# A decoder block: in the cross attention's steps, ScalarE takes this step's exponential ahead of the high part of the step behind it

## What was changed

In a step of the attention ScalarE first takes the exponential of step k, and then copies the high part of step k-1. Before, the copy came first. Waits and counts of the semaphores stay as they are, and no other engine's list changes.

```diff
                 elif kind == "scores":
                     k = arg[0]
-                    if k:
-                        high_part(act, b, k - 1)
                     rows = KT2[k % NT2][1]
                     act.wait_ge(s_made.sem, s_made.at(b, k + 1))
                     act.wait_ge(p_lo.sem, p_lo.at(b, k - 1))
                     act.activation(pf[0:rows, k % 2, :], ps_s[0:rows, :], ACT.Exp, scale=SCALE_B).then_inc(exp_done.sem, 1)
+                    if k:
+                        high_part(act, b, k - 1)
                 elif kind == "split":
                     high_part(act, b, arg[0])
```

## The computation

```python
x = _layernorm(x + _L0_attn_ref(x, L0_attn_w_qkv, L0_attn_w_o), axis=-1)
x = _layernorm(x + _L0_xattn_ref(x, ctx_4096, L0_xattn_Wq, L0_xattn_Wk, L0_xattn_Wv, L0_xattn_Wo), axis=-1)
x = _layernorm(x + _L0_ffn_ref(x, L0_ffn_lora_A, L0_ffn_lora_B, L0_ffn_W, L0_ffn_bias, L0_ffn_lora_weights), axis=-1)
...
# _L0_xattn_ref: 16 query heads, 4 key heads, head size 96; keys are 1601 context rows and 256 own rows
hidden = jnp.concatenate([context, latents], axis=1)
q = (latents @ Wq.T).reshape(b, q_len, H, HD)
k = (hidden @ Wk.T).reshape(b, s_len, KV, HD)
v = (hidden @ Wv.T).reshape(b, s_len, KV, HD)
...
scores = jnp.einsum('bkgqd,bksd->bkgqs', q, k) * scale
attn = jax.nn.softmax(scores.astype(jnp.float32), axis=-1).astype(q.dtype)
out = jnp.einsum('bkgqs,bksd->bkgqd', attn, v)
```

## Where the time went without the edit

| what | value |
|---|---|
| median of 3 runs | 1853.06 us (1852.13 to 1855.85) |
| profiled execution, its own time | 1856.05 us |
| its span in the trace | 1854.3 us |
| granted TensorE clock, mean | 0.995 |
| PE busy | 1802.3 us (97%) |
| DVE busy | 1236.0 us (67%) |
| ACT busy | 1153.7 us (62%) |
| exponential (L1485) x240 | 245.8 us busy, 127.1 us idle before it, 122.3 of these for PE's scores |
| high part (L1105) x240 | 254.4 us busy, 22.3 us idle before it, 16.3 of these for PE's values |
| low part (L1111) x240 | 308.1 us busy, 121.2 us idle before it, 120.7 of these for the high part |
| start of one exponential to that of the next, with one maxima unit between | 3.02 us (1338.50 to 1341.52 us of the timeline) |
| PE busy in 1316 to 1489 us, 58 steps of one batch | 171.14 of 173.00 us |

### Profiler output for the unedited kernel

How to read it: one execution, slowest core, us unless ns; L and a number is a source line. 1 busy time by engine, 2 the same in 40 slices (tenths; PEclk the granted TensorE clock), 3 DMA queues, 4 the chain that set the end, 5 groups by cost and what they waited for, 6 DMA issues and landing times.

```text
span 1854.3 us, 33965 instructions
## 1 busy us (share of the span) xinstructions
PE 1802.3 (97%) x12264; PEld 1536.0 (83%) x12264; DVE 1236.0 (67%) x2225; ACT 1153.7 (62%) x2000; POOL 731.6 (39%) x760
## 2 busy tenths in 40 slices
PE   7999999999999999899999999999999999999998
PEld 5888888888888788888878888879888788887776
DVE  5766666666666821578865678856788656788555
ACT  5766657666666642357785377774577854778621
POOL 5667758677685541302212112204022230115531
PEclk8999999999999999999999999999999999999999
DMA  5111102110120235410102301104011024200220
GB/s 177 30 29 30 46 11 57 28 28 28 28 57 12 80 146 195 124 32 21 34 27 68 89 5 33 34 24 123 21 28 33 25 66 128 96 16 10 89 94 29
DMA packets 69843, 103.36 MB, mean 56 GB/s; under 512 B 10325, under 2 KB 48597, under 8 KB 68953
## 3 DMA queue, kind: packets, MB, share of 16 engines
q1 hardware_dynamic: 69720, 101.69, 18.2%
HBM read 69.58 MB, written 20.99 MB: 49 GB/s over the span
## 4 chain that ended last, share of the span: by engine, by line
PE 52%; DVE 3%; ACT 3%; issue 2%; SPq 1%; DMA 0%; POOL 0%; ACTq 0%; DVEq 0%; POOLq 0%
PE b_o_ps L1355 16%; PE b_s L1331 14%; PE b_m L1298 4%; PE b_s L1267 3%; PE b_m L1378 3%; PE b_o_ps L1271 3%; PE b_s L1271 2%; PE b_o_ps L1267 2%; DVE b_mx L1579 1%; PE b_m L1290 1%; PE b_o_ps L1402 1%; ACT b_pf L1485 1%; ACT b_pr L1105 1%; ACT b_q L1474 0%; DVE b_kx L1565 0%
## 5 line engine op out<-in xcount | busy, mean ns | idle before, releaser
L1355 PE MATMUL b_o_ps<-b_pr,b_v 64*97 64x512 f32 x2880 | 411.2, 392 | 0.9
L1111 DVE TENSOR_TENSOR b_pr<-b_pf,b_pr 128x1024 fp32r<-128x1024 f32 (+1 forms) x240 | 308.1, 1284 | 121.2 <-ACT b_pr L1105 120.7
L1331 PE MATMUL b_s<-b_q,b_kx 64*128 64x512 f32 (+2 forms) x2400 | 330.8, 396 | 8.6 <-ACT b_pf L1485 4.6
L1485 ACT ACTIVATE b_pf<-b_s 128x1024 f32<-128x1024 f32 (+1 forms) x240 | 245.8, 1024 | 127.1 <-PE b_s L1331 122.3
L1355 PEld LDWEIGHTS b_o_ps<-b_pr,b_v 64*97 64x97 f32 x2880 | 271.6, 159 | 57.3 <-PE b_o_ps L1355 6.4
L1579 DVE TENSOR_REDUCE b_mx<-b_m 128x2 f32<-128x1024 f32 (+1 forms) x256 | 281.1, 1117 | 43.1 <-PE b_m L1298 41.0
L1331 PEld LDWEIGHTS b_s<-b_q,b_kx 64*128 64x128 f32 (+2 forms) x2400 | 240.4, 181 | 62.7 <-ACT b_pf L1485 24.4
L453 PE MATMUL a_ring<-a_xt,w_a 128*128 128x512 f32 x1128 | 278.0, 397 | 0.0
L1105 ACT ACTIVATE b_pr<-b_pf 128x1024 fp32r<-128x1024 f32 (+1 forms) x240 | 254.4, 1060 | 22.3 <-PE b_o_ps L1355 16.3
L453 PEld LDWEIGHTS a_ring<-a_xt,w_a 128*128 128x128 f32 x1128 | 208.2, 190 | 40.9
L509 PE MATMUL a_ring<-a_wo,a_y 128*128 128x512 f32 x768 | 191.1, 397 | 1.3 <-DVE a_y L732 1.3
(11 more groups left out here) (157 smaller groups left out, 2927.4 us busy)
## 6 DMA issues: line engine op xcount, KB each, us to landing
hraw<-in_ctx_t SPq DMA_DIRECT2D x92, 128.0 KB, 2.4
raw_a<-in_w_qkv SPq DMA_DIRECT2D x30, 384.0 KB, 3.2
raw_a<-in_w_o SPq DMA_DIRECT2D x32, 256.0 KB, 2.9
queries<-a_q SPq DMA_DIRECT2D x24, 256.0 KB, 2.0
attended<-b_y SPq DMA_DIRECT2D x32, 192.0 KB, 2.1
y_first<-attended SPq DMA_DIRECT2D x4, 1536.0 KB, 7.1
x_t<-a_xt SPq DMA_DIRECT2D x2, 2048.0 KB, 7.5
b_qraw<-queries SPq DMA_DIRECT2D x32, 128.0 KB, 2.8
```

The lines of the kernel that those rows point to most:

```text
L1111: e.tensor_tensor(pr[0:rows, k % LAG, LO, at], pf[0:rows, k % 2, at], f(pr[0:rows, k % LAG, HI, at]), ALU.subtract).then_inc(done.sem, 1)
L1331: mm = pe.matmul(ps_s[0:rows, s * BANK:(s + 1) * BANK], kx[at, p // 2, kc, t0:t0 + rows], q[at, p % 2, qc, :], start=i == 0, stop=i == len ...
L1355: mm = pe.matmul(sum_of(s), v[side(r), slot(2 * (p // 2) + s), a, t, :], pr[side(r), k % LAG, m, s * BANK:(s + 1) * BANK], start=t == 0 an ...
L1485: act.activation(pf[0:rows, k % 2, :], ps_s[0:rows, :], ACT.Exp, scale=SCALE_B).then_inc(exp_done.sem, 1)
```

## A guess before measuring

TensorE was taken to bound the attention steps and to follow a closed loop of 3.46 us per step; the terms add 47.5 us per batch, 190 us over four batches, giving 2040 us, range 1985 to 2065.

## Timing with the edit

Run time went up by 8.6%.

The changed kernel takes 2013.63 us (2010.31 to 2017.71), the kernel before 1854.45 us in the same comparison. The ratio is 1.0863, 95% interval 1.0838 to 1.0887: clearly slower. The profiled execution has a span of 2014.9 us against 1854.3 us, so 160.6 us are to be explained.

What follows compares the result with a forecast made beforehand.

Steps and rivals of the forecast that it cites:

- a closed loop: Attention steps: exponential, copy, subtraction and next exponential become one loop of 3.46 us per step, which TensorE has to follow.
- The loop's length: Attention steps: exponential to copy 1.06 us, copy to subtraction 1.09, subtraction to next exponential 1.31, together 3.46 us.
- Steps without and with one unit: Per batch, 23 steps without a maxima unit gain 0.89 us each, 20.5 us; 26 with one about 0.5, 13 us.
- Steps with two units: 11 steps per batch: reductions end some 0.75 us after the copy and hold back the subtraction, 8 us per batch.
- Row sums: Four steps per batch: sums of about 1.9 us on VectorE, behind a reduction, hold back the subtraction, 1.4 us each.
- The way to the other side: Attention steps: subtraction still hidden behind TensorE's work, loop never closes, about 1840 us; chance of faster 0.01, same 0.02.
- The waits of the copy for the values' matmuls: ScalarE's waits before the copy, 16.3 us in all, are saved but aren't on the path.

## Afterwards

### Why the prediction was right in its sum, and where its terms were off

**The main cause: the copy now comes one exponential later, and everything that hangs on it is late; this costs 159 us.** Before, ScalarE copied the high part of step k-1 before the exponential of step k; now it comes behind it. The delay acts in two ways.

**First, a closed loop.** The prediction was that exponential, copy, subtraction and the exponential after it would form a chain, since the exponential of step k reuses the buffer of step k-2 and so waits for a subtraction whose copy now starts only behind the exponential of step k-1. This is what the trace after shows: in 143 of the 188 counted steps with no or one maxima unit the gap from one exponential to the next is within 0.03 us of 3.32 us (before, the medians were 2.57 and 3.01 us), and ScalarE waits 210.4 us for the subtraction (before 2.8 us). A third exponential buffer, with the new order kept, took the wait away and the time from 2013.6 to 1948.7 us; in the old order the same buffer changed nothing (1851.9 us). The old order with one stricter wait that closes a loop took 2077.7 us. By itself the closed loop puts a floor of 236 gaps x 3.32 = 784 us under the attention steps, which took 695 us before: 88 us. Taken gap by gap, since a step that was longer than 3.32 us for other reasons pays nothing back, the estimate is some 100 us. Opening it gave back less, the 65 us measured, as other delays lie in the same steps: with the third buffer the steps with two units and those in which sums are copied are 14.5 us longer in all than with the loop.

**Second, VectorE's list.** VectorE works in list order, so a subtraction whose copy is late holds up what stands behind it: reductions, copies of sums, row sums. With the loop opened, 97 us of the loss were left, and the trace of that kernel shows TensorE waiting for VectorE: 33.0 us for reductions, 17.6 for the copy of sums, 8.5 for the row maxima, 8.0 for subtractions. Moving only VectorE's copy of the finished sums out of PSUM ahead of the subtraction, with the loop still closed, saved some 18 us (1995.3 us). With three buffers, the subtraction put behind the reductions gave 1930.9 us, and one also ahead of the row sums 1906.8 us. So some 42 of the 97 us come back by a new order of VectorE's list alone, with the same work. About 54 us stay: in the trace 40 in the attention steps, the values' wait for subtractions (24.2 us) among them, and 12 outside. Their cause is open: whether a better list would give them back, or whether the three steps between scores and values are too few for parts that are made an exponential later, was not tried.

**The loop's length: the mechanism right, the size off.** The prediction took 1.06 + 1.09 + 1.31 = 3.46 us; measured are 0.92 + 1.08 + 1.32 = 3.32 us. The 1.06 us from the start of an exponential to that of the copy had been read in the trace before, where the copy needed that very exponential, and so waited for its end. The copy after the change needs an older one, and starts 0.10 us before the exponential's 1.02 us are over. The Trainium skill states the same ("ScalarE: Activation LUTs", section "What ACT_TABLE_LOAD costs"): back-to-back activations overlap by about 93 ns; the trace agrees, with 0.10 us. Over 236 gaps the 0.14 us make 33 us too much.

**Steps without and with one unit: near, in part by luck.** Predicted were 20.5 and 13 us per batch; in the gaps counted they are 15.3 and 13.1 us (61.1 and 52.2 us over four batches). The first is less by the shorter loop, and because 21 gaps per batch are counted and not 23. Of the second, 13.1 us over four batches lie in the 16 gaps lengthened by row sums, which the prediction had counted by themselves; the 80 plain steps with one unit gained 0.45 us each, against the 0.5 us forecast.

**Steps with two units: another path than the forecast one.** The prediction let the reductions start 0.5 us into the loop and hold up the next subtraction by 0.75 us, 32 us in all. In the trace the reduction stands behind the late subtraction in VectorE's list, TensorE waits for it (1.23 us in a step read closely; such waits of TensorE come to 32.4 us in the kernel), the scores come late, and the next exponential waits for them (1.10 us there). So 20 of the 36 gaps counted are 3.7 us, 0.4 above the loop; 12 are at the loop's 3.32 us. The cost is 10.7 us in all.

**Row sums: the mechanism right, the size off.** The prediction let the row sums (two transposes and a reciprocal on VectorE) hold back the subtraction by 1.4 us, 24 us in all over 16 steps. They do hold it back, but the 16 gaps are 3.98 us, 0.66 above the loop, some 11 us in all: in a step read closely the reduction ahead of them started 0.17 us before the exponential, not 0.5 us into the loop.

**Missed: the copy of sums and the batch's end.** The prediction had no term for two places. In the fourth step of passes 2 to 4 the sums of the pass before are copied out of PSUM, and VectorE's copy stood behind the late subtraction, so that TensorE waited for it (17.6 us); the gaps of these steps grew by 22.6 us in all. At each batch's end both last copies come behind the last exponential, and the values wait for them (the kernel after):

```profile
1608.52 1.02 ACT L1483 ACTIVATE b_pf<-b_s 65x1024 f32<-65x1024 f32 x1 [1.35 <-DVE b_pr L1111]
...
1609.44 1.99 ACT L1105 ACTIVATE b_pr<-b_pf 128x1024 fp32r<-128x1024 f32 x2
1610.51 2.36 DVE L1111 TENSOR_TENSOR b_pr<-b_pf,b_pr 128x1024 fp32r<-128x1024 f32 x2 [2.09 <-ACT b_pr L1105]
...
1611.88 5.83 PE L1355 MATMUL b_o_ps<-b_pr,b_v 64*97 64x512 f32 x30 [2.37 <-DVE b_pr L1111]
```

From the last exponential to the first projection matmul of the next batch (1617.64 us) it is 9.1 us here, and was 5.4 us before:

```profile
1491.05 1.02 ACT L1485 ACTIVATE b_pf<-b_s 65x1024 f32<-65x1024 f32 x1 [0.44 <-PE b_s L1331]
...
1496.44 3.13 PE L1267 MATMUL b_s<-a_hid,w_kv 128*128 128x256 f32 x24
```

Over four batches that is most of the 14.0 us outside the steps. The time fell into the range, but the forecast sum of 190 us against 159 us measured is partly luck: the loop, the reductions and the row sums were priced too dear, and two terms of 22.6 and 14.0 us were left out.

**The way to the other side** of the prediction was a subtraction hidden behind TensorE's own work, at 1840 us. There is no slack to hide in: TensorE's own gap without units is 2.57 us, the loop 3.32 us. The waits of the copy for the values' matmuls (16.3 us) did vanish, to 0.0, and brought nothing, as they were off the path.

**The same gap in every step.** The third buffer ended ScalarE's waits for the subtraction, 210.4 us before it. The Trainium skill ("Perfetto Trace Analysis", section "Optimization Strategy") says that the same gap repeating on the engine that should be saturated can mean too few buffers for the next tile. The trace agrees for the loop. The other 97 us stayed with the third buffer in place.

### What to carry to other kernels

Where two engines hand a buffer round, write down for each operation what must precede it, through the other engines and back, and add up one round by starts in the trace. If a swap of two instructions takes one of the hand-overs out of the overlap, the round closes, and its length is the new floor of every step. Then ask what stands behind the delayed instruction in each engine's list: a third buffer opens the loop, but the late instruction still blocks the list. Here 97 us stayed with the loop open, and a new order of the list alone gave 42 of them back.

### What the runs showed of the hardware that was not expected

TensorE's granted clock, 1.00 throughout the attention steps before, falls in the third batch of the changed kernel in two of the three steps in which sums are copied out (the fourth step of passes 2 and 4). The stretches of the timeline around one of them (start and end, length, PE, PEld, DVE, ACT, POOL busy us, then the granted clock, DMA share and GB/s), and one around the same step of the pass behind it:

```profile
1456.00:1458.00 2.00, 1.35 (x10) 0.78 (x10) 1.15 (x2) 1.30 (x2) 0.00 (x0) 1.00 0.00 0
1458.00:1460.00 2.00, 1.18 (x6) 1.00 (x8) 1.81 (x3) 1.83 (x2) 0.00 (x0) 0.71 0.00 0
1460.00:1462.00 2.00, 2.00 (x12) 1.67 (x12) 1.83 (x2) 0.13 (x1) 0.00 (x0) 0.50 0.04 8
...
1512.00:1530.00 18.00, 15.05 (x126) 11.59 (x128) 14.01 (x15) 10.78 (x13) 0.40 (x1) 1.00 0.01 2
```

TensorE stood still for 1.47 us before 1458.82 us, then worked at the lower level, 1.2 GHz (0.50 of 2.4 GHz), while busy all the time. From this step's exponential to the next it is 6.67 us; in the same step of the pass behind it, where the clock stayed at 1.00, it is 5.10 us. The Trainium skill ("TensorE: Matmul & The Clock Gate", section "What's actually happening") says that the clock is gated by how busy TensorE has been, and the trace agrees in that the fall follows a wait. But the wait alone doesn't decide it: in the pass behind, TensorE waited 1.46 us for the same copy, and the clock stayed at 1.00. At the batch's end the clock falls too, to 0.57 in 1612 to 1616 us, so a part of the 3.7 us lost there is the clock.

With VectorE's copy of sums moved ahead, the wait for it was gone and the clock of the same batch stayed at 1.00 until its last steps (0.85 in 1580 to 1600 us); the kernel's mean clock went from 0.983 to 0.989. So a wait of 1.5 us on TensorE was followed in some steps by about 1.5 us more at the lower clock. Of the 18 us that this move saved a part is probably the clock; no run shows it apart.
